# One transfer for each of the q and k stores, and attention rows two batches ahead: a fused attention and channel-mix kernel

## The chip, the cores and the metric

The kernel runs on 1 core of one Trainium2 chip. The metric is the device time of one execution in microseconds; the time before is 6603.83 us, the median of 3 runs (6593.18 to 6608.06).

## The reference, cut to what matters

```python
x = L0_attn_x                                   # 16 x 1024 x 256, float32
x = x + attention(layernorm(x))                 # 8 heads of 32
x = x + channel_mix(layernorm(x))

# attention, for each of 16 x 8 groups (batch, head):
scores = q @ k.T / sqrt(32)                     # 1024 x 1024
threshold = top_k(scores, 512)[..., -1:]
scores = where(scores < threshold, -1e9, scores)
out = softmax(scores) @ v                       # then @ Wo + bo over all heads

# channel mix: x_prev is x shifted by one row
r = sigmoid((mu_r * x + (1 - mu_r) * x_prev) @ W_r.T)
k = (mu_k * x + (1 - mu_k) * x_prev) @ W_k.T
out = r * (square(relu(k)) @ W_v.T)
```

Each row of scores keeps its upper half, so the threshold has to be found exactly, and q and k are each split into three bfloat16 parts (high, middle, low) whose products give the scores nearly in float32.

## The kernel before, in words

There are three stages, one after the other, with the five engines' programs written out by hand and tied by semaphores. Every transfer is issued by SP, in program order: a wait in SP's program holds back every transfer behind it. Each stage is a block of its own, which the next one enters only when all engines have left it.

**Stage one, `project` (from line 70).** It loops over 16 batches, software-pipelined: in iteration b the engines work on batch b+2 (statistics, `row_statistics`), b+1 (normalised rows and their transposes), b (the q, k and v products, `do_p`), b-1 and b-2 (shifts for the threshold search, `do_s`, `do_t`). TensorE multiplies into `p_pj`; ScalarE writes the high part of q (`qp[par][:, 0, ...]`, line 390), VectorE the residue `p_qrest` (line 297), ScalarE the middle part (line 401), GpSimd the low part (line 254); k goes the same way (lines 413, 364, 421, 261). `qp` and `kp` have two buffers. SP then stores the parts to memory in `q_parts` and `k_parts`, in twelve transfers a batch (lines 211 and 219), each one chunk of 4 heads and one part. The rows of x for batch b+2 are loaded by line 201 into one of two buffers; the load stands at the head of SP's iteration b, behind the k stores of iteration b-1. VectorE ends its iteration with the statistics of those rows (line 273), then waits for GpSimd's `p_rstd`, normalises (line 284) and takes the q residues of the next batch.

**Stage two, `attend` (from line 562).** It loops over the 128 groups, again software-pipelined. SP loads each group's parts twice: for the scores (`load_a`, into `qa`, `qb`, `ka`, `kb`, one iteration before use) and again for the distances to the threshold (`load_d`, into `qa2` and so on). Both go through `load` (lines 724 to 731): eight transfers, of which three read parts 0 and 1 of a group (`qa` twice, `ka` once), one reads parts 0 and 2 (`qb`), and four read one part. TensorE makes scores (lines 1233, 1235) and distances (1252, 1254, 1257) and multiplies with v (1268); ScalarE, VectorE and GpSimd search the threshold and take exponents.

**Stage three, `finish` (from line 1291).** It loops over 16 batches. `attention_rows` on VectorE (line 1447) multiplies the attention output `f_a_sum` by the inverse sums `f_a_inv` into `f_aT`; TensorE multiplies by Wo (line 1584); `residual` adds x; then come normalisation, transposes (1573), the mixes on VectorE (1484), TensorE's k products (1607), r and v products (both 1584), the gate product (1504) and the output (1508). `f_a_sum`, `f_a_inv` and `f_aT` have one buffer each. SP's `load(b)` waits until the attention rows of batch b-1 are made (`a_ready`), issues four transfers for a (lines 1381, 1382, 4 heads outermost each), waits for the residual of b-1 and issues x (line 1385); then the output of batch b-2 is stored (line 1389).

## Time and profile before

| | |
|---|---|
| time before, median of 3 | 6603.83 us |
| the profiled execution's own time | 6612.45 us |
| its span | 6610.7 us |
| granted TensorE clock, mean over the span | 0.859 |
| TensorE matmul busy | 4822.6 us, 73% |
| VectorE busy | 4955.3 us, 75% |
| ScalarE busy | 5035.4 us, 76% |
| GpSimd busy | 3470.3 us, 52% |
| bytes moved | 401.65 MB, mean 61 GB/s |

The profiled execution is one of several; its time lies 8.6 us above the median. The busy shares are means over three stages that have different limits, so they say little by themselves: each stage has to be read apart, by what the engines wait for and by what SP's queue is doing. In the rows, SPq is the issuing of a transfer: its length is how long SP was held by it. The DMA share is the mean over the 16 DMA engines, so one that is busy alone shows as 0.06.

### The profile page before, as it was taken

What the parts mean: (1) busy time and instruction counts of PE and PEld (TensorE: products, weight loads), DVE (VectorE), ACT (ScalarE), POOL (GpSimd) and SP (SyncE); (2) the same over time, 40 slices, a digit from 0 to 9 for tenths busy, and PEclk for the clock granted to TensorE, in tenths of its full rate; (3) what the DMA queues carried; (4) which work ended last, traced back from release to release, by engine and by line L of the source; (5) the groups of instructions that cost most, each with busy time, mean ns of one, the idle gap of its engine ahead of it and who ended that gap; (6) DMA issues with size and microseconds to landing.
All of it is one profiled execution on the core that took longest, in us unless ns stands there. A gap on an engine that the chain in (4) does not pass through costs nothing. (4 is left out here: it accounts for less than half of the span.)

```text
span 6610.7 us, 105948 instructions
## 1 busy us (share of the span) xinstructions
PE 4822.6 (73%) x24252; PEld 2277.9 (34%) x24652; DVE 4955.3 (75%) x8051; ACT 5035.4 (76%) x8882; POOL 3470.3 (52%) x6900
## 2 busy tenths in 40 slices
PE   7766377677776776777777777677777677666887
PEld 4443123233332332332333333233333233224666
DVE  6654588787887887877778887778887878765776
ACT  3333689799998998998989999889999899862333
POOL 2222456566665665665666666566656566542322
PEclk9887788888888888888888888888888888887898
DMA  3443111111111111111111111111111111113332
GB/s 127 135 129 120 53 40 53 38 52 50 47 47 46 47 47 46 47 50 43 47 51 53 48 47 47 46 47 50 54 48 47 46 47 47 46 32 110 110 114 76
DMA packets 425704, 401.65 MB, mean 61 GB/s; under 512 B 217329, under 2 KB 284913, under 8 KB 424689
## 3 DMA queue, kind: packets, MB, share of 16 engines
q1 hardware_dynamic: 424688, 391.55, 20.6%
q14 instruction: 798, 6.53, 0.3%
q8 instruction: 218, 3.57, 0.2%
HBM read 288.36 MB, written 102.24 MB: 59 GB/s over the span
## 5 line engine op out<-in xcount | busy, mean ns | idle before, releaser
L946 ACT ACTIVATE sign_out<-Z,tneg 128x1024 bf16<-128x1024 f32 x3072 | 3510.7, 1145 | 256.6 <-DVE Z L1117 197.1
L1117 DVE TENSOR_SCALAR_CACHE_REDUCE Z<-ps_s,shift_in 128x1024 f32<-128x1024 f32 x1024 | 1298.3, 1280 | 662.3 <-PE ps_s L1235 577.0
L806 POOL TENSOR_SCALAR Y<-Z,y_scale,y_bias 128x1024 f32<-128x1024 f32 x1024 | 1387.3, 1363 | 224.1 <-issue 173.2
L969 ACT ACTIVATE PR<-ps_d 128x512 f32<-128x512 f32 x2048 | 1214.2, 593 | 373.6 <-PE ps_m L1268 204.3
L1268 PE MATMUL ps_m<-PR,v_in 128*64 128x512 f32 x4096 | 1165.4, 649 | 349.5 <-ACT PR L969 349.5
L1252 PE MATMUL ps_d<-qa,ka 128*128 128x512 bf16 x1793 | 744.3, 415 | 714.1 <-DVE M L1107 612.7
L1128 DVE MAX8 cand<-Y 128x8 f32<-128x1024 f32 x1024 | 1234.7, 1215 | 0.0
L1233 PE MATMUL ps_s<-ka,qa 128*128 128x512 bf16 x1919 | 850.0, 443 | 279.6 <-DVE Z L1117 164.6
L1254 PE MATMUL ps_d<-qb,kb 128*128 128x512 bf16 x2048 | 872.5, 426 | 89.2 <-ACT PR L969 59.0
L1123 DVE TENSOR_SCALAR Y<-Y 128x1024 int32<-128x1024 int32 x1024 | 778.0, 760 | 187.0 <-POOL Y L806 187.0
L1257 PEld LDWEIGHTS ps_d<-identb,M 128*128 128x128 bf16 x8192 | 706.9, 107 | 602.4 <-issue 208.5
L1235 PE MATMUL ps_s<-kb,qb 128*128 128x512 bf16 x2048 | 879.7, 430 | 22.2 <-issue 19.6
L1257 PE MATMUL ps_d<-identb,M 128*128 128x128 bf16 x8192 | 883.5, 236 | 0.0
L1107 DVE TENSOR_SCALAR M<-Z,thr 128x1024 bf16<-128x1024 f32 x1024 | 700.6, 747 | 132.6 <-POOLq L930 72.3
L1252 PEld LDWEIGHTS ps_d<-qa,ka 128*128 128x128 bf16 x2048 | 211.4, 103 | 1407.0 <-issue 490.4
L946 ACT ACTIVATION_READ_ACCUMULATOR sign_out<-Z,tneg 128x1 f32 x3072 | 602.8, 196 | 0.0
L1233 PEld LDWEIGHTS ps_s<-ka,qa 128*128 128x128 bf16 x2048 | 225.4, 110 | 843.0 <-DVE Z L1117 378.7
L832 POOL TENSOR_SCALAR below<-e 128x8 f32<-128x8 f32 x128 | 30.3, 237 | 912.8 <-DVEq L1181 912.8
L1268 PEld LDWEIGHTS ps_m<-PR,v_in 128*64 128x64 f32 x4096 | 209.3, 139 | 563.8 <-ACT PR L969 483.4
L1414 POOL TENSOR_TENSOR f_x<-f_x,f_bo 128x256 f32<-128x256 f32 x128 | 157.8, 1268 | 254.4 <-DMA f_x<-in_L_attn_x_dram 254.4
L1235 PEld LDWEIGHTS ps_s<-kb,qb 128*128 128x128 bf16 x2048 | 225.3, 110 | 180.8 <-issue 79.3
L441 PE MATMUL p_pj<-p_xT,p_wk 128*128 128x512 f32 x256 | 151.4, 723 | 136.2 <-DVE p_qrest L297 136.2
(173 smaller groups left out, 5488.3 us busy)
## 6 DMA issues: line engine op xcount, KB each, us to landing
qa<-q_parts SPq DMA_DIRECT2D x512, 128.0 KB
ka<-k_parts SPq DMA_DIRECT2D x256, 128.0 KB
ka<-k_parts SPq DMA_DIRECT2D x512, 64.0 KB
qb<-q_parts SPq DMA_DIRECT2D x256, 128.0 KB
kb<-k_parts SPq DMA_DIRECT2D x512, 64.0 KB
q_parts<-p_qp SPq DMA_DIRECT2D x96, 256.0 KB
k_parts<-p_kp SPq DMA_DIRECT2D x96, 256.0 KB
att<-oT SPq DMA_DIRECT2D x256, 66.0 KB
```

What stands on the lines that cost most here:

```text
L806: nc.gpsimd.tensor_scalar(Y[t % YRING][:, :], zo[:, t, :], y_scale[:, t:t + 1], y_bias[:, t:t + 1], ALU.mult, ALU.add).then_inc(y_ready, 1)
L946: nc.scalar.activation(sign_out[t % 2][:, :], source[:, t, :], ACT.Sign, bias=at[:, t:t + 1], scale=BELOW, accum_out=acc[r][:, t:t + 1]).t ...
L969: nc.scalar.activation(PR[j % PRING][:, :], ps_d[j % DB][:, :], ACT.Exp, scale=SCALE).then_inc(exp_done, 1)
L1117: nc.vector.tensor_scalar(zn[:, t, :], ps_s[t % 2][:, :], shift_in[old][:, t:t + 1], None, ALU.add, ALU.max, accum_out=top[:, t:t + 1]).th ...
L1123: nc.vector.tensor_scalar(y, y, TURN_BITS, None, ALU.bitwise_xor).then_inc(turned_y, 1)
L1128: nc.vector.max(cand[:, t, :], Y[t % YRING][:, :]).then_inc(ranked, 1)
L1233: nc.tensor.matmul(ps_s[t % 2][:, s], qa[new][:, t * P:(t + 1) * P], ka[new][:, s], start=True, stop=False)
L1235: last = nc.tensor.matmul(ps_s[t % 2][:, s], qb[new][:, t * P:(t + 1) * P], kb[new][:, s], start=False, stop=True)
L1252: nc.tensor.matmul(ps_d[j % DB][:, :], ka2[par][:, t * P:(t + 1) * P], qa2[par][:, s], start=True, stop=False)
L1254: nc.tensor.matmul(ps_d[j % DB][:, :], kb2[par][:, t * P:(t + 1) * P], qb2[par][:, s], start=False, stop=False)
L1257: last = nc.tensor.matmul(ps_d[j % DB][:, i * P:(i + 1) * P], M[:, nh * (T // NB) + i, t * P:(t + 1) * P], identb[:, :], start=False, stop ...
L1268: last = nc.tensor.matmul(ps_m[h * COLS:(h + 1) * COLS, :], v_in[par][:, t, :], PR[(NB * t + h) % PRING][:, :], start=(t == 0), stop=(t == ...
```

## The change

Three things change.

In stage one the parts lie as chunk, part, row inside a partition (`[P, CH, PARTS, N]` instead of `[P, PARTS, CH, N]`), and in memory as head, dimension, part, row instead of head, part, dimension, row. One transfer stores all parts of q of a batch, and one those of k. The k store of batch b-1 moves into iteration b, behind the load of x and ahead of the shift.

In stage two the same loads read from the new layout: two parts of a group are no longer one block of 64 rows.

In stage three VectorE makes the attention rows of batch b+2 between the normalisation and the gate products of batch b, instead of those of batch b+1 at its start; the rows of batch 1 are made ahead of the loop.

```diff
-        qp = two(sb, "p_qp", [P, PARTS, CH, N], BF16)
-        kp = two(sb, "p_kp", [P, PARTS, CH, N], BF16)
+        qp = two(sb, "p_qp", [P, CH, PARTS, N], BF16)
+        kp = two(sb, "p_kp", [P, CH, PARTS, N], BF16)
...
-        STORES = 16 * CH * PARTS
+        STORES = 16
...
                 if do_p and do_stats:
                     sp.wait_ge(xn_ready, b + 1)
                     sp.dma_start(xt[par][:, :, :], x[b + 2].rearrange("(t p) d -> p t d", p=P)).then_inc(x_loaded[par], 16)
+                if do_s:
+                    sp.wait_ge(k_low, b)
+                    sp.wait_ge(k_mid, b)
+                    sp.dma_start(ks[b - 1].rearrange("c h d i n -> (h d) c (i n)"),
+                                 kp[old][:, :, :, :].rearrange("p c i n -> p c (i n)")).then_inc(k_stored[old], 16)
                 if do_t:
...
                 if do_p:
                     sp.wait_ge(q_low, b + 1)
                     sp.wait_ge(q_mid, b + 1)
-                    for c in range(CH):
-                        for i in range(PARTS):
-                            sp.dma_start(qs[b, c, :, i, :, :], qp[par][:, i, c, :]).then_inc(q_stored[par], 16)
+                    sp.dma_start(qs[b].rearrange("c h d i n -> (h d) c (i n)"),
+                                 qp[par][:, :, :, :].rearrange("p c i n -> p c (i n)")).then_inc(q_stored[par], 16)
...
-                    sp.wait_ge(k_low, b + 1)
-                    sp.wait_ge(k_mid, b + 1)
-                    for c in range(CH):
-                        for i in range(PARTS):
-                            sp.dma_start(ks[b, c, :, i, :, :], kp[par][:, i, c, :]).then_inc(k_stored[par], 16)
...
-                    nc.gpsimd.tensor_tensor(qp[par][:, 2, :, :], qrest[:, :, :], qp[par][:, 1, :, :],
+                    nc.gpsimd.tensor_tensor(qp[par][:, :, 2, :], qrest[:, :, :], qp[par][:, :, 1, :],
...
-            def batch(b, more=True):
-
-                if more:
-                    attention_rows(b + 1)
+            def batch(b, more=True, rows=True):
+
                 for i in (1, 0):
...
                 if more:
                     normalise(b + 1)
+                if rows:
+                    attention_rows(b + 2)
...
-            over_batches(dve, batch, ahead=True)
+            attention_rows(1)
+            batch(0)
+            with dve.Fori(1, B - 2) as b:
+                batch(b)
+            batch(B - 2, rows=False)
+            batch(B - 1, more=False, rows=False)
...
-    qs = nc.dram_tensor("q_parts", [B, CH, GH, PARTS, HD, N], BF16, kind="Internal").ap()
-    ks = nc.dram_tensor("k_parts", [B, CH, GH, PARTS, HD, N], BF16, kind="Internal").ap()
+    qs = nc.dram_tensor("q_parts", [B, CH, GH, HD, PARTS, N], BF16, kind="Internal").ap()
+    ks = nc.dram_tensor("k_parts", [B, CH, GH, HD, PARTS, N], BF16, kind="Internal").ap()
...
-    attend(nc, qs.rearrange("b c h i d n -> (b c h) i d n"), ks.rearrange("b c h i d n -> (b c h) i d n"),
+    attend(nc, qs.rearrange("b c h d i n -> (b c h) i d n"), ks.rearrange("b c h d i n -> (b c h) i d n"),
```

SP's queue in stage one, batches 0 and 1, before (x is the load of rows, `q_parts` and `k_parts` are the stores; x6 is six equal rows):

```order
L201 DMA p_x<-in_L_attn_x_dram 128x8x256
L211 DMA q_parts<-p_qp 4x32x1024 x6
L213 DMA v_rows<-p_va 128x8x256
L219 DMA k_parts<-p_kp 4x32x1024 x6
L201 DMA p_x<-in_L_attn_x_dram 128x8x256
```

The same place now:

```order
L202 DMA p_x<-in_L_attn_x_dram 128x8x256
L215 DMA q_parts<-p_qp 128x2x3072
L218 DMA v_rows<-p_va 128x8x256
L202 DMA p_x<-in_L_attn_x_dram 128x8x256
L206 DMA k_parts<-p_kp 128x2x3072
```

The k store has moved behind the next load of x, and both stores have 128 rows outermost instead of 4.

SP's queue in stage two, the loads of one group, before (sizes are of the tile filled; the digit in `qa0` is the buffer):

```order
L724 DMA qa0<-q_parts 64x1024
L725 DMA qa0<-q_parts 64x1024
L726 DMA ka0<-k_parts 64x1024
...
L728 DMA ka0<-k_parts 32x1024
L729 DMA qb0<-q_parts 64x1x1024
```

The same place now:

```order
L724 DMA qa0<-q_parts 64x1x1024
L725 DMA qa0<-q_parts 64x1x1024
L726 DMA ka0<-k_parts 64x1x1024
...
L728 DMA ka0<-k_parts 32x1024
L729 DMA qb0<-q_parts 64x1x1024
```

Nothing moved, but the three loads of parts 0 and 1 now have the form that the load of parts 0 and 2 had all along: an access that can't be merged into 64 rows, two parts outermost on the side of the memory.

VectorE in stage three, batch 0 up to the loop, before (`f_aT` are the attention rows, `f_mix` the mixes):

```order
L1447 TENSOR_TENSOR f_aT<-f_a_sum,f_a_inv 128x512 x4
L1484 SCALAR_TENSOR_TENSOR f_mix<-f_hT,f_mu,f_prev 128x1024 x4
L1457 TENSOR_TENSOR f_x<-f_x,f_pj 128x512 x4
...
L1495 TENSOR_TENSOR f_kact<-f_kact,f_pj 128x512 x4
L1473 TENSOR_SCALAR f_xn<-f_x,f_mv,f_rstd 128x256 x8
L1504 TENSOR_TENSOR f_res<-f_gate,f_pj 128x512 x4
L1508 TENSOR_TENSOR f_res<-f_res,f_x_kept 128x2048
```

The same place now:

```order
L1493 TENSOR_TENSOR f_kact<-f_kact,f_pj 128x512 x4
L1473 TENSOR_SCALAR f_xn<-f_x,f_mv,f_rstd 128x256 x8
L1447 TENSOR_TENSOR f_aT<-f_a_sum,f_a_inv 128x512 x4
L1504 TENSOR_TENSOR f_res<-f_gate,f_pj 128x512 x4
L1508 TENSOR_TENSOR f_res<-f_res,f_x_kept 128x2048
```

The four attention-row products now stand ahead of the gate products, and the next batch begins with the mixes.

## Rows read from the trace of the kernel before

**Rows 1.** Busy time by stretch: length, engines' busy us (instructions), PEclk, DMA share, GB/s.

```profile
0.00:677.00 677.00, 456.10 (x2096) 277.53 (x2112) 379.19 (x896) 224.96 (x285) 159.10 (x70) 0.84 0.39 126
677.00:5942.00 5265.00, 3855.44 (x20096) 1610.33 (x20480) 4146.27 (x6416) 4599.46 (x8321) 3126.45 (x6682) 0.86 0.17 47
5942.00:6610.70 668.70, 511.11 (x2060) 390.03 (x2060) 429.89 (x739) 211.02 (x276) 184.75 (x148) 0.87 0.34 104
```

**Rows 2.** Timeline of SP's queue, stage one: start us, us, what is issued.

```profile
325.07 18.57 SPq L219 DMA_DIRECT2D k_parts<-p_kp  x6
344.29 1.75 SPq L201 DMA_DIRECT2D p_x<-in_L_attn_x_dram  x1
```

**Rows 3.** Busy time by stretch, while k and q pieces move, and while x does.

```profile
295.00:297.00 2.00, 2.00 (x12) 1.22 (x12) 0.69 (x2) 2.00 (x2) 0.00 (x0) 1.00 0.27 100
...
307.00:309.00 2.00, 2.00 (x11) 1.77 (x10) 1.10 (x4) 0.00 (x0) 0.00 (x0) 1.00 1.00 337
```

**Rows 4.** Line 201, who waited for it: us in total, times.

```profile
  DVE p_bst L273: 53.6, 11
```

**Rows 5.** Timeline of VectorE, the q residues of batches 0 and 13.

```profile
57.70 2.71 DVE L297 SCALAR_TENSOR_TENSOR p_qrest<-p_pj,p_bq,p_qp 128x512 f32<-128x512 f32 x4
...
569.94 2.71 DVE L297 SCALAR_TENSOR_TENSOR p_qrest<-p_pj,p_bq,p_qp 128x512 f32<-128x512 f32 x4
```

**Rows 6.** VectorE's last work in stage one; landing times of the shifts, line 204.

```profile
628.77 0.23 DVE L335 TENSOR_SCALAR p_sq<-p_ps_s 128x64 f32<-128x64 f32 x1 [0.69 <-PE p_ps_s L523]
...
DMA to landing us min/median/max: 5.2/11.4/12.9
```

**Rows 7.** Stage two: a stretch behind a qb load; timeline of first scores and distances' loads.

```profile
3041.50:3042.00 0.50, 0.00 (x0) 0.00 (x0) 0.50 (x2) 0.50 (x2) 0.00 (x0) 0.50 0.14 46
...
699.99 0.59 PE L1233 MATMUL ps_s<-ka,qa 128*128 128x512 bf16 x1 [71.26 <-DMA shift_in<-shifts]
...
5767.26 0.51 SPq L724 DMA_DIRECT2D qa<-q_parts  x1
...
5809.89 0.38 PE L1252 MATMUL ps_d<-qa,ka 128*128 128x512 bf16 x1 [0.92 <-DVE M L1107]
```

**Rows 8.** Stage three: SP's output stores; DMA by stretch; a piece of the chain of waits.

```profile
6122.67 0.39 SPq L1389 DMA_DIRECT2D out_dram<-f_res  x1
...
6497.85 0.39 SPq L1389 DMA_DIRECT2D out_dram<-f_res  x1
...
6124.00:6126.00 2.00, 0.00 (x0) 0.00 (x0) 2.00 (x3) 2.00 (x3) 2.00 (x3) 0.50 1.04 347
6134.00:6136.00 2.00, 2.00 (x10) 1.70 (x9) 0.77 (x2) 0.00 (x0) 0.00 (x0) 1.00 0.25 100
...
5956.56 24.89 DMA f_a_inv<-rsum
```

**Rows 9.** Stage three: timeline around one batch's end, line 1484's durations, two chain pieces.

```profile
5981.46 2.50 DVE L1447 TENSOR_TENSOR f_aT<-f_a_sum,f_a_inv 128x512 f32<-128x512 f32 x4 [29.41 <-DMA f_a_inv<-rsum]
...
6119.77 2.72 DVE L1508 TENSOR_TENSOR f_res<-f_res,f_x_kept 128x2048 f32<-128x2048 f32 x1
...
6122.41 4.61 DVE L1447 TENSOR_TENSOR f_aT<-f_a_sum,f_a_inv 128x512 f32<-128x512 f32 x4
6122.58 1.90 ACT L1532 COPY f_x_kept<-f_x 128x2048 f32<-128x2048 f32 x1 [0.82 <-DVE f_res L1508]
...
6124.39 4.26 ACT L1536 ACTIVATE f_prev<-f_hT,f_omu 128x1024 f32<-128x1024 f32 x4
...
6127.16 8.71 PE L1584 MATMUL f_pj<-f_wo,f_aT 128*128 128x256 f32 x32 [6.02 <-DVE f_aT L1447]
...
L1484 DVE SCALAR_TENSOR_TENSOR f_mix<-f_hT,f_mu,f_prev x64: 1270/1280/1751, 6013.2 to 6580.2; 128x1024 f32<-128x1024 f32 x64
...
6135.88 6.87 PE f_pj L1607 x16
6142.74 13.83 PE f_pj L1584 x64
```

More of the change, by code:

```diff
@@ L197, in iteration @@
                 do_stats, do_x, do_p, do_s, do_t = stages(b, steady)
+                old = 1 - par
                 if do_p and do_stats:
@@ L260, in iteration @@
                     wait(pool, k_stored[par], before(b, par, STORES))
-                    nc.gpsimd.tensor_tensor(kp[par][:, 2, :, :], krest[:, :, :], kp[par][:, 1, :, :],
+                    nc.gpsimd.tensor_tensor(kp[par][:, :, 2, :], krest[:, :, :], kp[par][:, :, 1, :],
                                             ALU.subtract).then_inc(k_low, 1)
@@ L296, in q_left @@
                     dve.wait_ge(q_high, U * b + u + 1)
-                    nc.vector.scalar_tensor_tensor(qrest[:, g, s], pj[u][:, :], bq_col[:, g:g + 1], qp[par][:, 0, g, s],
+                    nc.vector.scalar_tensor_tensor(qrest[:, g, s], pj[u][:, :], bq_col[:, g:g + 1], qp[par][:, g, 0, s],
                                                    ALU.add, ALU.subtract).then_inc(q_rest, 1)
@@ L354, in iteration @@
                         dve.wait_ge(w_done, U * (b - 1) + u + 1)
-                        nc.vector.tensor_tensor(prod[:, g, s], pj[u][:, :], qp[old][:, 0, g, s],
+                        nc.vector.tensor_tensor(prod[:, g, s], pj[u][:, :], qp[old][:, g, 0, s],
                                                 ALU.mult).then_inc(w_taken, 1)
@@ L363, in iteration @@
                         dve.wait_ge(k_high, CH * b + g + 1)
-                        nc.vector.scalar_tensor_tensor(krest[:, g, :], kT[:, g, :], kneg[:, g:g + 1], kp[par][:, 0, g, :],
+                        nc.vector.scalar_tensor_tensor(krest[:, g, :], kT[:, g, :], kneg[:, g:g + 1], kp[par][:, g, 0, :],
                                                        ALU.add, ALU.subtract).then_inc(k_rest, 1)
@@ L389, in iteration @@
                         act.wait_ge(q_done, U * b + u + 1)
-                        nc.scalar.activation(qp[par][:, 0, g, s], pj[u][:, :], ACT.Identity,
+                        nc.scalar.activation(qp[par][:, g, 0, s], pj[u][:, :], ACT.Identity,
                                              bias=bq_col[:, g:g + 1]).then_inc(q_high, 1)
@@ L400, in iteration @@
                     act.wait_ge(q_rest, U * (b + 1))
-                    nc.scalar.copy(qp[par][:, 1, :, :], qrest[:, :, :]).then_inc(q_mid, 1)
+                    nc.scalar.copy(qp[par][:, :, 1, :], qrest[:, :, :]).then_inc(q_mid, 1)
                 if do_x:
@@ L412, in iteration @@
                     for g in range(CH):
-                        nc.scalar.activation(kp[par][:, 0, g, :], kT[:, g, :], ACT.Identity,
+                        nc.scalar.activation(kp[par][:, g, 0, :], kT[:, g, :], ACT.Identity,
                                              bias=kneg[:, g:g + 1]).then_inc(k_high, 1)
@@ L420, in iteration @@
                     act.wait_ge(k_rest, CH * (b + 1))
-                    nc.scalar.copy(kp[par][:, 1, :, :], krest[:, :, :]).then_inc(k_mid, 1)
+                    nc.scalar.copy(kp[par][:, :, 1, :], krest[:, :, :]).then_inc(k_mid, 1)
             run(act, iteration)
@@ L480, in turn_k @@
                         last = nc.tensor.transpose(tp[u % 2][:, 0:D].bitcast(BF16)[:, i * P:(i + 1) * P],
-                                                   kp[old][:, 0, k, t * P:(t + 1) * P], identb[:, :])
+                                                   kp[old][:, k, 0, t * P:(t + 1) * P], identb[:, :])
                     last.then_inc(k_turned, 1)
@@ L515, in weighted @@
                         bank_free(u)
-                    nc.tensor.matmul(pj[u][:, :], cm[:, g, :], qp[old][:, 0, g, s], start=True, stop=True).then_inc(w_done, 1)
+                    nc.tensor.matmul(pj[u][:, :], cm[:, g, :], qp[old][:, g, 0, s], start=True, stop=True).then_inc(w_done, 1)
                 def head_sums():
```

## The prediction, made blind

> **What bounds the kernel now.** Read the stages first, then each stage's queue and waits, then the chain of waits.
>
> The busy times by stretch cut the span at the first instruction of each stage: 677 us of projections, 5265 us of attention, 669 us for the end [rows 1]. The middle stage moves 47 GB/s and no engine is full; the first and the last move 126 and 104 GB/s.
>
> In the first stage look at SP's queue, not at an engine. In one batch the six k pieces keep SP from 325.07 for 18.57 us, and x goes out only behind them, at 344.29 [rows 2]. While q or k pieces move, 0.27 of the DMA engines are busy at 100 GB/s; while x and v move, all are, at 337 GB/s [rows 3]. So each narrow piece runs on about 4 of 16 engines, and its access has 4 heads outermost (4x32x1024 in the order); x and v have 128 outermost. The queue is the bound: x sits behind k, and VectorE waits for x 53.6 us in 11 batches [rows 4]. The same queue makes the tail: VectorE's last work starts at 628.77, yet stage two begins only at 677 [rows 1, 6].
>
> In the last stage the chain of waits is TensorE's from batch to batch. Stores of the output at 6122.67 and 6497.85 are ten batches apart, 37.52 us each [rows 8]. TensorE stands 6.02 us before the Wo products, waiting for f_aT [rows 9].
>
> **The change, part by part.**
>
> *Stores of q and k.* Twelve narrow pieces of 0.26 MB (12 x 2.6 us at 100 GB/s = 31 us) become two stores of 1.57 MB with 128 outermost. By the x and v row they run at 229 to 337 GB/s, about 5 to 7 us each. The traffic of a batch, 3.15 MB of q and k and 2.10 MB of x and v, then takes 16 to 23 us. VectorE's residue of q starts at 57.70 in batch 0 and at 569.94 in batch 13 [rows 5]: 512.24 us less the 53.6 of waits is 458.6 over 13, a period of 35.3 us set by the engines. 23 is under 35.3, so the queue is no longer the bound and the 53.6 us go.
>
> *x ahead of k.* In SP's order x now follows v of the batch before, some 34 us before its statistics. Queued behind the moved k store are the shift, q and v stores; k's wait is for GpSimd's last k part, which comes while q is still being split, so nobody waits for them: each buffer is reused two batches later. Zero of its own, since wide stores alone would nearly do it; without them x ahead would still be worth something (rival 3).
>
> *Tail.* After 629.0 only the last shift remains: 0.4 for ScalarE and 0.4 to issue it, then 5.2 to 12.9 us to land [rows 6], and about 2 to leave the block. The k store is issued by 625 and ends by 632. So stage two begins at 637 to 645 on the old scale instead of 677: 32 to 40 us; I take 40, since the 5.2 belongs to the emptiest queue. Strided access of ScalarE, VectorE and GpSimd to qp and kp leaves element counts as they are; the nearest row for a strided operand is none, so I bound it by 0 and 0.3 us a batch and take 0. First stage: -53.6 - 40 = -94 (bounds -100 to -75).
>
> *Loads of q and k.* This is the side that pays. qa (twice) and ka used to read two parts that lay together, 64 rows outermost; now the parts are 3 rows apart, and the access is like that of qb, two outermost. After a qb load only 0.14 of the engines are busy, at 46 GB/s [rows 7]: 131 KB in 2.8 us. A group has 8 such loads instead of 2: 23 us of narrow traffic (at 46 GB/s), up to 30 if the pair gives 36, in a period of 5265/128 = 41.1 us. The loads for distances are issued from 5767.26 and first read at 5809.89, 42.6 us later [rows 7]; those for scores are issued earlier still. It is hidden, with over 10 us left. If the cover were gone, each us costs 128. At the start it is bare: the first scores begin at 699.99 waiting for a load [rows 7]; three loads go from about 0.6 us (wide) to 2.8, 6.6 us, of which the old queue hid some. I take +3 (0 to 8).
>
> The Trainium skill, page "DMA: Bandwidth & Descriptors", section "Why a DMA increments its semaphore by 16 and not by 1", says the number of DMA engines is the largest up to 16 that divides the slowest dimension of both sides. By that rule the stores go from 4 to 16 and these loads from 16 to 2, so it speaks for one half of the change and against the other. The trace agrees on both kinds (0.27 and 0.14 busy). At that page's 27 GiB/s an engine a load of 131 KB on two takes about 2.3 us, an estimate from the page; the sum would stay where it is.
>
> *Attention rows two batches ahead.* VectorE's four f_aT products move from before the mix to before the output products. TensorE's Wo products can start right behind its transposes. What is late next? The mix. From the end of the output product: copy of x2 1.90, half of 4.26 for prev, four mixes of 1.28, TensorE 6.87 + 13.83, output 2.72 [rows 9], and one residual and one gate product, 0.68 each (a quarter of the 2.71 for q's residues, of the same shape [rows 5]). That is 1.90 + 2.13 + 5.12 + 20.70 + 2.72 + 1.36 = 33.9, and eight handovers that I estimate at 0.1: 34.7. TensorE now idles before the k products instead: it ran the Wo products in 8.71 us after the 6 us idle, and the granted clock was 0.50, the lower level of 1.2 GHz, before them [rows 8, 9]; 32 equal ones take half of 13.83, 6.9. If the clock falls in the new gap of about 4 us, add up to 1.7. Engine period 34.7 to 36.4.
>
> But there is a second loop. a_sum and a_inv also have 4 outermost: 2.10 MB at 100 GB/s (0.25 busy) [rows 8] is 21 us, and the first one took 24.89 [rows 8]. Their issue used to wait for f_aT, and they had until the next batch's start. Now they are issued right behind the output store and are needed half a batch later. Loop: the store (347 GB/s) [rows 8] holds all engines until about 4.2 after its batch ends, loads 21 to 25, landing 0.5, f_aT 2.50 to 4.61 [rows 8, 9], four gate products 2.7, output 2.72: 33.6 to 39.7, middle 36.6. Two loops near 35.5 and 36.6; x's load, queued behind a, gives residual_bias 3 us less than 10 of slack, not a third. I take a period of 35.8, nearer the lower end, since the loads now start with the queue already running. 14 batches (1 to 14) x (37.52 - 35.8) = -24.
>
> The Trainium skill, page "SBUF — State Buffer", section "Who interferes with whom", says a VectorE operation with both inputs in SBUF contends with GpSimd's reads. The rows show the size: f_aT took 2.50 with GpSimd idle and 4.61 beside its bias additions [rows 9]. By the rule f_aT costs 2.1 less here if x lands after a, which moves the second loop, not the first.
>
> **Sum.** -94 + 3 - 24 = -115. The profiled execution took 6612.45, so 6497; the median shown is 6603.83, 8.6 lower, which gives 6489. I predict 6490.
>
> **Rivals.**
>
> 1. *Late attention rows.* The second loop wins at its upper end, 37.5 to 39.7. For: 0.25 busy and 24.89 us. Against: 24.89 contains the queue's start. Then the last stage gives 0 to +30 and the total is 6603.8 - 91 + 15 = 6528, from 6513 to 6543.
> 2. *Slower: the attention stage waits for its narrow loads.* It decides where 8 loads plus the rest exceed the period of 41.1, that is above 4.7 us a load where the row says 2.8. For: two engines carry everything. Against: 46 GB/s. At 5.5 us a load, 44 + 4 = 48 us a group: +7 x 128 = +900, 7390; even at 4.9, over 100 us and slower than before.
> 3. *The new stores stay narrow*, so the change doesn't do what it says. Then q and k take 31 us and x and v 5 more on those engines: period 37 instead of 39.4, -31, no tail, total 6603.8 - 31 + 3 - 24 = 6552. Against: v, also a store with 128 outermost, is wide.
> 4. *A little of the cover goes in attention* (a slow group's loads, code fetched over the same DMA engines): 0.1 to 0.3 us a group, 6505 to 6530.
>
> **How the numbers follow.** Forecast 0.58, rival 1 0.22, rival 4 0.12, rival 3 0.04, rival 2 0.04. The forecast's own range is 6465 to 6510: first stage -100 to -75, last -45 to -10. Adding most of rivals 1 and 4, 6460 to 6532. A change under 0.2% (13 us) can't be told from none here; faster 0.95, same 0.01, slower 0.04.
>
> **What would show it.** The k store and q store each with all DMA engines busy; no wait of VectorE for x from batch 2 on; stage two beginning near 583; spacing of q's residue near 35.3. SP's queue in attention spread over some 25 us a group, with group period unchanged; first scores 3 us later after the block's start. In the last stage no wait of TensorE for f_aT but one of some 4 us before the k products, and either no wait of f_aT for a_inv (forecast) or one of several us in every batch (rival 1). It would be wrong if the period of a group grew, or if x still waited.

## The result

The changed kernel takes 6489.39 us (median of 4 runs, 6484.15 to 6493.86), the kernel before 6599.62 us beside it (4 runs, 6593.18 to 6608.06): a ratio of 0.983, 95% interval 0.9815 to 0.9849. That is 1.7% less time, with an interval clear of 1. The forecast was 6490 us. The total is right; its parts are not all right: the last stage gained a third of what was forecast, and the attention stage's trace moved the other way.

The profiled execution of the changed kernel took 6486.04 us (span 6484.3), against 6612.45 us before. The busy time by stretch, cut again at the first instruction of each stage (length, engines' busy us, granted TensorE clock, DMA share, GB/s), answers to [rows 1]:

```profile
0.00:575.76 575.76, 454.49 (x2112) 275.33 (x2112) 378.25 (x896) 224.58 (x285) 159.14 (x70) 0.90 0.42 148
575.76:5822.89 5247.13, 3895.21 (x20480) 1604.34 (x20480) 4155.30 (x6416) 4594.84 (x8321) 3118.53 (x6683) 0.86 0.16 47
5822.89:6484.30 661.41, 518.31 (x2060) 384.05 (x2060) 386.80 (x739) 211.11 (x276) 147.77 (x148) 0.87 0.35 105
```

The engines' busy times hardly moved, but the lengths did: 101.3 us less in the first stage, 17.9 in the second, 7.2 in the last, 126.4 in all between these two executions. The medians are 110.2 us apart; the profiled execution of before took 13 us more than its median, that of the changed kernel 3 us less.

**First stage.** SP's queue in one batch (start, us, what is issued) answers to [rows 2]:

```profile
328.64 0.43 SPq L202 DMA_DIRECT2D p_x<-in_L_attn_x_dram  x1
337.25 0.37 SPq L206 DMA_DIRECT2D k_parts<-p_kp  x1
357.31 0.39 SPq L215 DMA_DIRECT2D q_parts<-p_qp  x1
```

Where k took 18.57 us of the queue in six pieces, its one store takes 0.37. While it moves, 0.73 of the DMA engines are busy at 300 GB/s, and while q and v move all are, at 396 GB/s. That is near the wide row of [rows 3], not the narrow one:

```profile
337.00:341.00 4.00, 0.65 (x1) 0.50 (x2) 4.00 (x11) 0.00 (x0) 0.22 (x1) 0.60 0.73 300
...
358.00:362.00 4.00, 4.00 (x20) 3.50 (x19) 3.48 (x6) 0.30 (x1) 0.00 (x0) 1.00 1.01 396
```

The residues of q that VectorE takes in iterations 0 and 13 (they belong to batches 1 and 14, and so do the ones of [rows 5]), VectorE's last work of the stage and GpSimd's first work of stage two answer to [rows 5, 6]:

```profile
57.67 2.71 DVE L297 SCALAR_TENSOR_TENSOR p_qrest<-p_pj,p_bq,p_qp 128x512 f32<-128x512 f32 x4
...
515.10 2.71 DVE L297 SCALAR_TENSOR_TENSOR p_qrest<-p_pj,p_bq,p_qp 128x512 f32<-128x512 f32 x4
...
571.50 0.23 DVE L335 TENSOR_SCALAR p_sq<-p_ps_s 128x64 f32<-128x64 f32 x1 [0.68 <-PE p_ps_s L523]
...
575.76 0.21 POOL L774 MEMSET identb<- 128x128 bf16 x1 [7.95 <-POOLq L73]
```

The period is (515.10 - 57.67) / 13 = 35.2 us instead of 39.4, and from VectorE's last work to stage two are 4.0 us instead of 48.1.

**Last stage.** VectorE's timeline over one batch; what an instruction waited before it began stands in brackets:

```profile
6127.92 0.69 DVE L1493 TENSOR_TENSOR f_kact<-f_kact,f_pj 128x512 f32<-128x512 f32 x1
...
6133.02 2.67 DVE L1473 TENSOR_SCALAR f_xn<-f_x,f_mv,f_rstd 128x256 f32<-128x256 f32 x8
6142.31 2.50 DVE L1447 TENSOR_TENSOR f_aT<-f_a_sum,f_a_inv 128x512 f32<-128x512 f32 x4 [6.62 <-DMA f_a_inv<-rsum]
6144.73 2.48 DVE L1504 TENSOR_TENSOR f_res<-f_gate,f_pj 128x512 f32<-128x512 f32 x4
6147.30 2.81 DVE L1508 TENSOR_TENSOR f_res<-f_res,f_x_kept 128x2048 f32<-128x2048 f32 x1
6154.23 4.87 DVE L1482 SCALAR_TENSOR_TENSOR f_mix<-f_hT,f_mu,f_prev 128x1024 f32<-128x1024 f32 x4 [4.12 <-ACT f_prev L1541]
6159.02 2.48 DVE L1457 TENSOR_TENSOR f_x<-f_x,f_pj 128x512 f32<-128x512 f32 x4
```

The k activations and the normalisation are done by 6135.7; then VectorE stands 6.62 us until f_a_inv lands, makes the rows, and then takes the four v products without a further wait (one row of four f_res). Only after the addition can the mixes begin, behind 4.12 us for prev. TensorE in the same batch; the Wo products no longer wait, the k products do, where [rows 9] had it the other way:

```profile
6147.66 7.07 PE L1589 MATMUL f_pj<-f_wo,f_aT 128*128 128x256 f32 x32
6159.75 9.40 PE L1612 MATMUL f_pj<-f_mix,f_wT 128*128 128x512 f32 x16 [5.02 <-DVE f_x L1457]
```

The profile's chain of waits (the work that ended last, followed back), one turn of it:

```profile
6142.31 0.17 DVE f_aT L1447
...
6147.30 2.82 DVE f_res L1508
6150.14 0.05 SPq L1389
6150.29 0.40 SPq L1389
...
6154.17 25.13 DMA f_a_inv<-rsum
6179.41 0.17 DVE f_aT L1447
```

This turn is rival 1's loop: store, loads, rows, gate products, addition, 37.1 us. The chain passes through such a load nine times in the 16 batches. In the others it goes over TensorE, as here from one addition to the next:

```profile
6184.39 2.83 DVE f_res L1508
...
6196.85 9.63 PE f_pj L1612 x16
6206.48 10.37 PE f_pj L1589 x48
...
6221.61 2.82 DVE f_res L1508
```

In that batch the two loops meet within 0.3 us: f_aT began at 6216.63, after 6.21 us of waiting for f_a_inv, and the product that the chain names ended at 6216.85, while the gate products could start only behind f_aT, at 6219.04. So the chain alone doesn't decide between the two loops. The waits point at the loads, since VectorE waits for f_a_inv in all 16 batches, and the experiments below settle it. Stores of the output at 6001.48 and 6373.61 are ten batches apart, 37.21 us each, against 37.52 [rows 8]. VectorE waits for f_a_inv 127.4 us in all; before it waited 38.5 us, in 2 waits.

### The profile page after: what moved, and what is told of

The parts are those of the page before. It is cut to its first block and busy times, and to the rows that moved or that the text cites. A ratio compares the mean times of both kernels' runs of the same rounds, so it can differ in the third digit from the quotient of the medians.

```text
span 6484.3 us, 106007 instructions
## 1 busy us (share of the span) xinstructions
PE 4868.0 (75%) x24652; PEld 2263.7 (35%) x24652; DVE 4920.3 (76%) x8051; ACT 5030.5 (78%) x8882; POOL 3425.4 (53%) x6900
## 5 line engine op out<-in xcount | busy, mean ns | idle before, releaser
L1117 DVE TENSOR_SCALAR_CACHE_REDUCE Z<-ps_s,shift_in 128x1024 f32<-128x1024 f32 x1024 | 1298.2, 1280 | 606.4 <-PE ps_s L1235 535.4
L1252 PE MATMUL ps_d<-qa,ka 128*128 128x512 bf16 x2048 | 873.2, 426 | 755.5 <-DVE M L1107 622.5
L1268 PE MATMUL ps_m<-PR,v_in 128*64 128x512 f32 x4096 | 1150.0, 641 | 349.6 <-ACT PR L969 349.6
L1233 PE MATMUL ps_s<-ka,qa 128*128 128x512 bf16 x2048 | 886.1, 433 | 247.8 <-DVE Z L1117 163.7
L1235 PE MATMUL ps_s<-kb,qb 128*128 128x512 bf16 x2048 | 864.0, 422 | 0.0
L1414 POOL TENSOR_TENSOR f_x<-f_x,f_bo 128x256 f32<-128x256 f32 x128 | 120.8, 980 | 266.1 <-DMA f_x<-in_L_attn_x_dram 266.1
L1254 PEld LDWEIGHTS ps_d<-qb,kb 128*128 128x128 bf16 x2048 | 214.1, 105 | 98.6 <-issue 17.8
```

The costliest lines, as they stand in the source:

```text
L1117: nc.vector.tensor_scalar(zn[:, t, :], ps_s[t % 2][:, :], shift_in[old][:, t:t + 1], None, ALU.add, ALU.max, accum_out=top[:, t:t + 1]).th ...
L1233: nc.tensor.matmul(ps_s[t % 2][:, s], qa[new][:, t * P:(t + 1) * P], ka[new][:, s], start=True, stop=False)
L1235: last = nc.tensor.matmul(ps_s[t % 2][:, s], qb[new][:, t * P:(t + 1) * P], kb[new][:, s], start=False, stop=True)
L1252: nc.tensor.matmul(ps_d[j % DB][:, :], ka2[par][:, t * P:(t + 1) * P], qa2[par][:, s], start=True, stop=False)
L1254: nc.tensor.matmul(ps_d[j % DB][:, :], kb2[par][:, t * P:(t + 1) * P], qb2[par][:, s], start=False, stop=False)
L1268: last = nc.tensor.matmul(ps_m[h * COLS:(h + 1) * COLS, :], v_in[par][:, t, :], PR[(NB * t + h) % PRING][:, :], start=(t == 0), stop=(t == ...
```

## Experiments

All lengths below are from each run's trace. "First" is the begin of stage two (its first memset), "second" runs from its first load to the last stage's first DMA, "last" from there to the end; the 13 us between "first" and "second" are stage two's start, before its first load. The batch period of the last stage is the mean over its middle batches. Ratios are to the kernel before, run beside each on the same chip. Each diff is cut to what matters, and is against the kernel that its text names.

| kernel | first | second | last | period | median | ratio (95%) |
|---|---|---|---|---|---|---|
| before | 677.1 | 5252.1 | 668.6 | 37.5 | 6599.6 | 1 |
| changed | 575.8 | 5234.2 | 661.4 | 37.2 | 6489.4 | 0.983 (0.9815-0.9849) |
| changed, again | 578.0 | 5234.7 | 662.9 | 37.1 | 6491.7 | 0.984 (0.9818-0.9867) |
| stores only | 576.6 | 5240.3 | 669.1 | 37.5 | 6497.5 | 0.984 (0.9823-0.9857) |
| rows only | 666.4 | 5232.1 | 665.1 | 37.4 | 6589.9 | 0.9985 (0.9972-0.9997) |
| order only | 628.6 | 5249.2 | 672.5 | 37.7 | 6555.4 | 0.993 (0.9910-0.9946) |
| prev first, on before | 665.9 | 5243.4 | 666.9 | 37.5 | 6597.2 | 1.0005 (0.9991-1.0019) |
| a loads split | 576.6 | 5230.4 | 628.6 | 35.8 | 6454.5 | 0.979 (0.9775-0.9809) |
| a loads first | 577.1 | 5231.3 | 647.6 | 35.9 | 6470.9 | 0.982 (0.9800-0.9840) |
| prev first | 575.7 | 5237.0 | 659.7 | 37.3 | 6488.3 | 0.984 (0.9822-0.9856) |
| a first + prev first | 577.7 | 5241.7 | 583.8 | 31.6 | 6412.9 | 0.972 (0.9705-0.9743) |
| split + both | 576.4 | 5230.5 | 563.1 | 31.6 | 6387.3 | 0.968 (0.9660-0.9708) |
| wide stage-two loads | 576.6 | 5254.9 | 665.6 | 37.4 | 6499.9 | 0.984 (0.9827-0.9861) |
| split + both + wide loads | 576.6 | 5248.8 | 562.4 | 31.6 | 6402.2 | 0.970 (0.9686-0.9713) |

### The change taken apart

**Wide stores, old order.** The layout and the two wide stores, with k's store behind v's as before, and the last stage as before. Against the changed kernel, without the lines of the last stage:

```diff
-                if do_s:
-                    sp.wait_ge(k_low, b)
-                    sp.wait_ge(k_mid, b)
-                    sp.dma_start(ks[b - 1]...).then_inc(k_stored[old], 16)
...
                     sp.dma_start(vs[b]...).then_inc(v_stored[par], 16)
+                    sp.wait_ge(k_low, b + 1)
+                    sp.wait_ge(k_mid, b + 1)
+                    sp.dma_start(ks[b]...).then_inc(k_stored[par], 16)
```

> The kernel before with the new layout of the parts and one store each for q and k, but SP's order as it was (x, shift, q, v, k of the same batch), and the attention rows of the last stage where they were. Theory A (the narrow stores alone held SP, and the order adds nothing once they are wide): the first stage is as short as with the whole change, its last VectorE instruction to stage two's first memset at 575 to 579 us instead of 677.09, so about -100 us; the x load is issued some 9 us later in each batch but still lands at least 7 us before the batch statistics need it, with no wait of VectorE for p_x. Theory B (the order carries part of it): VectorE waits for p_x in most batches, and the first stage ends 10 us or more later than with the whole change, at 586 us or later. On stage two this run is a test as well: if its 17.9 us less came with the layout of the parts, it is 12 to 20 us shorter here too; if it is the spread of single executions, it can be anything within 10 us of the kernel before. Time by A: 6480 to 6500 us; by B: 6495 to 6540 us.

Theory A. The first stage ends at 576.6, the period of the residues is 35.2 us, and VectorE's wait for x is down to the first load:

```profile
DVE p_bst L272 <- DMA p_x<-in_L_attn_x_dram: 6.4, 1, 6.4
```

In the queue the x load now follows k's store at once, 10 us later than in the changed kernel:

```profile
338.09 0.37 SPq L217 DMA_DIRECT2D k_parts<-p_kp  x1
338.67 0.40 SPq L202 DMA_DIRECT2D p_x<-in_L_attn_x_dram  x1
...
363.75 2.70 DVE L272 BATCH_NORM_STATS2 p_bst<-p_x 128x6 f32<-128x256 f32 x8
```

Its statistics begin 25 us after its issue, so the order adds nothing once the stores are wide. The time, 6497.5 us, is in theory A's range too.

**New order, narrow stores.** On the kernel before: x ahead of the k store of the batch before, all else as it was:

```diff
+                if do_s:
+                    sp.wait_ge(k_low, b)
+                    sp.wait_ge(k_mid, b)
+                    for c in range(CH):
+                        for i in range(PARTS):
+                            sp.dma_start(ks[b - 1, c, :, i, :, :], kp[1 - par][:, i, c, :])...
...
-                    sp.wait_ge(k_low, b + 1)
-                    sp.wait_ge(k_mid, b + 1)
-                    for c in range(CH):
-                        for i in range(PARTS):
-                            sp.dma_start(ks[b, c, :, i, :, :], kp[par][:, i, c, :])...
```

> The kernel before with SP's new order in the first stage alone (x ahead of the k store of the batch before), the stores of q and k still six narrow transfers each. Theory A (SP's own queue is what sets the period: per batch 12 to 13 us for q, 2 to 3 for v, 15 to 19 for k, 2 for x, 5 for the shift, 37 to 41 us in all): VectorE no longer waits for p_x, but waits appear for the stores of q and k on POOL instead, and the first stage gets 0 to 15 us shorter; time 6585 to 6600 us. Theory B (the 53.6 us of waits for p_x were the cost, and go with the order): the first stage is 45 to 55 us shorter, 6545 to 6555 us.

Theory B: the stage is 48 us shorter than in the trace of before, and 38 and 37 us shorter than in the two other runs with the first stage unchanged. VectorE's work keeps a period of 35.6 us, almost that of the wide stores. What theory A left out is slack: with x ahead, VectorE's waits for it are down to 11.0 us in 4, and no engine waits for a store of q or k in this trace, since these have two buffers. The queue falls behind the engines and pays at the end. VectorE's last work here and stage two's first are 51 us apart, and SP is still busy with these issues:

```profile
577.26 0.22 DVE L336 TENSOR_SCALAR p_sq<-p_ps_s 128x64 f32<-128x64 f32 x1 [0.65 <-PE p_ps_s L524]
...
583.82 13.50 SPq L217 DMA_DIRECT2D q_parts<-p_qp  x6
597.37 2.41 SPq L219 DMA_DIRECT2D v_rows<-p_va  x1
599.88 15.64 SPq L207 DMA_DIRECT2D k_parts<-p_kp  x6
615.56 7.39 SPq L210 DMA_DIRECT2D shifts<-p_shift  x2
```

So the narrow stores cost two separable things. Nearly all the waits for x (some 50 us) go with either edit; the tail goes with wide stores alone (43 to 51 us in the four traces with narrow stores, 4 to 5 in those with wide ones). The two edits together (575.8 and 578.0) are worth no more than the stores alone (576.6).

**Attention rows alone.** The last stage's VectorE order of the changed kernel on the kernel before:

```diff
-                if more:
-                    attention_rows(b + 1)
...
+                if rows:
+                    attention_rows(b + 2)
...
```

> The kernel before with the attention rows of the last stage made two batches ahead, and nothing else. The trace after the change has 37.17 us from one out store to the next where the kernel before has 37.52, so theory A (the rows are worth the same with or without the other part) expects 0.3 to 0.4 us a batch, the last stage 5 to 8 us shorter, VectorE waiting about 16 times for f_a_inv, and a median of 6590 to 6596 us. Theory B (in the changed kernel something from outside the stage held it back) expects a period of 35.8 us and 24 us less. Stage two is then unchanged in code and in its inputs' layout: if the 17.9 us less belong to the layout, stage two here is as long as before to within 5 us.

Theory A in kind: 16 waits for f_a_inv, and 0.9985 of the time of before, an interval that ends just short of 1. The period is 37.4, only 0.1 us less where A had 0.3 to 0.4.

```profile
DVE f_aT L1447 <- DMA f_a_inv<-rsum: 124.9, 16, 29.3
```

Moving the rows shortens the last stage by 3.5 us here, and by 7.7 us between "stores only" and the changed kernel; 24 was forecast.

### What holds the last stage

The turn of the chain shown above gives two places to cut the load loop: make the loads faster, or let them start before the store.

**a loads head by head.** On the changed kernel, 16 transfers of 32 rows in place of 4 of 4 heads:

```diff
-                for c in range(CH):
-                    sp.dma_start(a_sum[:, c, :], att[b, c * GH:(c + 1) * GH, 0:HD, :]).then_inc(a_loaded, 16)
-                    sp.dma_start(a_inv[:, c, :], ...
+                for h in range(H):
+                    c, s = h // GH, slice(h % GH * HD, (h % GH + 1) * HD)
+                    sp.dma_start(a_sum[s, c, :], att[b, h, 0:HD, :]).then_inc(a_loaded, 16)
+                    sp.dma_start(a_inv[s, c, :], rsum[b, h:h + 1, :].broadcast_to([HD, N])).then_inc(a_loaded, 16)
...
-                dve.wait_ge(a_loaded, 16 * 2 * CH * (b + 1))
+                dve.wait_ge(a_loaded, 16 * 2 * H * (b + 1))
```

> The changed kernel with the loads of a_sum and a_inv of the last stage made head by head, 32 rows of 1024 each: 16 transfers a batch instead of 4. Theory A (the loop of the a loads is what holds the period at 37.17 us: from their first issue at 6151.22 to the rows at 6179.41 are 28.2 us, and VectorE waits 6.3 to 6.6 us for f_a_inv in each batch): the wait for f_a_inv goes in all but the first batches. Then the chain right behind it decides. In the trace after the change the v products end at 6145.56, the four f_res follow the rows from 6144.73 and the addition ends at 6150.11; with the rows made at 6135.7 the addition could end at about 6149.0, and ScalarE's copy of x, the prev activations, the mixes, the residual and the k products wait for it in turn. So the period becomes 36.0 to 36.2 us, the stage 13 to 17 us shorter, the time 6470 to 6480 us. Theory B (the four wide-looking loads are slowed by the bytes they move, not by being few): the wait for f_a_inv stays above 4 us a batch and the period at 37.

Theory A. While they move, all DMA engines are busy, at 246 GB/s, not a quarter of them at 100 as in [rows 8]:

```profile
6126.00:6135.00 9.00, 5.35 (x20) 3.77 (x19) 7.16 (x8) 3.90 (x4) 0.00 (x0) 0.83 1.05 246
```

This is what the rule on the slowest dimension would have (the Trainium skill, page "DMA: Bandwidth & Descriptors", section "Why a DMA increments its semaphore by 16 and not by 1"): 4 outermost gives four DMA engines, 32 gives sixteen. Only the first wait for f_a_inv is left (14.2 us), and the period is 35.8 us. The time fell 35 us, 15 us more than expected: I had counted the period alone, but the first loads of the stage are bare, and their wait fell as well.

**a loads ahead of the store.** On the changed kernel, the same four loads, issued when their buffers come free:

```diff
             with sp.Fori(2, B - 1) as b:
-                load(b)
+                load_x(b)
+                load_a(b + 1)
                 store(b - 2)
```

> The changed kernel with the four a loads of the last stage left as they are, but issued ahead of the out store in SP's queue (order x load, a loads, store). Theory A (after the change the a buffers are free at 6144.8 us, but SP waits for f_res until 6150.3 with the a loads behind it): the loads start 6 us earlier in each batch, VectorE's wait of 6.3 us for f_a_inv goes to 0 to 1 us, and the period falls to the chain behind it, 36.0 to 36.5 us: 10 to 17 us less, 6472 to 6480 us. Theory B (the a loads go no faster since they now run beside the x load and the store): the wait stays above 4 us and the period above 36.9 us.

The loads now start at 6133.06, the store follows at 6143.72, and in the middle batches the rows wait for nothing (3 waits for f_a_inv are left, 42.6 us). VectorE waits for TensorE's v products instead. This is theory A, at 6470.9 us one below its range:

```profile
6130.40 2.49 DVE L1456 TENSOR_TENSOR f_aT<-f_a_sum,f_a_inv 128x512 f32<-128x512 f32 x4
6135.31 0.69 DVE L1513 TENSOR_TENSOR f_res<-f_gate,f_pj 128x512 f32<-128x512 f32 x1 [2.42 <-PE f_pj L1598]
...
5999.98 0.41 SPq L1392 DMA_DIRECT2D out_dram<-f_res  x1
...
6358.79 0.41 SPq L1392 DMA_DIRECT2D out_dram<-f_res  x1
```

Ten batches in 358.8 us: 35.9. Two different cuts of the load loop end at the same 35.8 to 35.9 us, so this is the loop behind it. It is the engine loop that the prediction put at 34.7 to 36.4.

**prev ahead of the copy.** That engine loop goes from the addition to ScalarE's copy of x, which must not overwrite what the addition reads, then prev, the mixes, the residual, the k products. prev needs nothing of the copy:

```diff
-                act.wait_ge(y_taken, 4 * b + 4)
-                wait(act, res_ready, b)
-                nc.scalar.copy(x2_kept[:, :, :], x2[:, :, :]).then_inc(kept, 1)
                 act.wait_ge(x_copied, 4 * b + 4)
...
+                act.wait_ge(y_taken, 4 * b + 4)
+                wait(act, res_ready, b)
+                nc.scalar.copy(x2_kept[:, :, :], x2[:, :, :]).then_inc(kept, 1)
```

> The changed kernel with one reordering on ScalarE in the last stage: the four prev activations ahead of the copy of x to f_x_kept, which waits for the addition of the batch before. Theory A (loop of the a loads: store waits for the addition, the loads behind it take 28.2 us, rows 2.5, f_res and addition 5.3, some 37.0 in all): the period stays at 37.0 to 37.3 us, the time within 5 us of the changed kernel. Theory B (the chain addition, copy, prev, mix, residual, k products sets the period, and the a loads only end beside it): the period falls by 2 to 3.6 us and the time to 6440 to 6462 us. Either way TensorE's idle time ahead of the k products gets shorter if the mixes come earlier.

Theory A: nothing moves while the a loads hold the period. The same edit on the kernel before, where the rows and the mixes stand back to back on VectorE:

> The kernel before with the prev activations ahead of the copy of x on ScalarE in the last stage, and nothing else. Theory A (in the kernel before VectorE makes the attention rows and the mixes back to back at the start of each batch, 4.6 and 5.8 us, and these, not prev, are what TensorE and the residual wait for): the period falls by no more than 0.6 us from 37.52, the time is 6588 to 6602 us. Theory B (the chain copy, prev, mix bounds the kernel before as it does the changed one): the period falls by 1.5 us or more, the time to 6578 us or less.

Theory A again: its median ratio is 1.0005, its period 37.5.

**Both cuts.** The last two diffs together, a loads ahead of the store and prev ahead of the copy:

> The changed kernel with both edits in the last stage: a loads ahead of the out store, and prev ahead of the copy on ScalarE. Theory A (two loops of nearly the same length, the a loads' 37.0 us and the chain over the copy 36.0 us): only with both cut does the period fall clearly. The prev activations can begin at 6148.5 instead of 6152.0, the mixes end 3.5 us earlier, and the period comes to 32.5 to 34.0 us, the stage 45 to 65 us shorter, the time 6425 to 6445 us. If TensorE's idle time of 5 us ahead of the k products falls to 2 us or less, these products should run at the full granted clock, some 7.1 us instead of 9.3 us, which is part of the lower end. Theory B (one of the two alone carries it): the period is that of the better of the two single edits.

Theory A, and more than it: 31.6 us a batch, 6412.9 us. Alone the edits gave about 20 and 2 us; together 78. The mixes wait 1.96 us for prev where they waited 4.12, TensorE waits 1.49 us instead of 5.02, and its k products take 7.13 us instead of 9.40:

```profile
6129.71 4.87 DVE L1491 SCALAR_TENSOR_TENSOR f_mix<-f_hT,f_mu,f_prev 128x1024 f32<-128x1024 f32 x4 [1.96 <-ACT f_prev L1547]
...
6135.23 7.13 PE L1620 MATMUL f_pj<-f_mix,f_wT 128*128 128x512 f32 x16 [1.49 <-DVE f_x L1466]
```

With the split loads as well, all three diffs on the changed kernel:

> The changed kernel with three edits in the last stage: a loads head by head (16 of 32 x 1024), issued ahead of the out store, and prev ahead of the copy on ScalarE. With the first and third together but the loads still four a batch, the period was 31.6 us and VectorE waited for f_a_inv only at the start (28.7 us longest). Theory A (the period is now set by TensorE and VectorE alone): it stays 31.5 to 31.7 us, and only the start of the stage gains, where the first loads of all are waited for: head by head that wait was 14.2 us instead of 28.8 us, so the stage is 13 to 20 us shorter than with two edits, the time 6392 to 6402 us. Theory B (the a loads still end close to the period's limit): the period falls below 31 us too, the time below 6390 us.

6387.3 us, 0.968 of the kernel before: the period stays, and the waits for f_a_inv fall from 44.6 us (4) to 14.5 us (1). The period is theory A's; the time came 5 us below A's range and is one that B allowed. This is the fastest version of the study, some 100 us under the changed kernel.

### Stage two's 17.9 us

The forecast was +3 us, the trace said -17.9. The changed kernel once more:

> The changed kernel once more, beside the kernel before on the same chip. If stage two's 17.9 us between the two traces was the spread of single executions, its length is now anywhere within 5228 to 5256 us; the last stage is 658 to 667 us with a period of 37.0 to 37.5 us, the first stage ends at 575 to 578 us, and the median is 6484 to 6500 us. If stage two is really faster in the changed kernel, it is again within 5 us of 5234 us.

5234.7 us, which fits both readings. The four traces with the old layout of the parts (before, rows only, order only, prev first on before) have 5252.1, 5232.1, 5249.2 and 5243.4; the eight with the new layout and its narrow loads 5230.4 to 5241.7. The means are 5244 and 5235. "Rows only" runs stage two unchanged and has 5232.1, inside the range of the new layout, so at least the larger part of the 17.9 us is the spread of single executions: over this work single runs of the kernel before lie between 6574.6 and 6618.4 us. Whether the 9 us between the means are real is not shown.

**Stage two's loads made wide.** On the changed kernel, one part at a time, 32 rows, which makes 12 loads a group instead of 8:

```diff
-                sp.dma_start(q_a[0:64, :], q[0:2]).then_inc(loaded, 16)
-                sp.dma_start(q_a[64:128, :], q[0:2]).then_inc(loaded, 16)
-                sp.dma_start(k_a[0:64, :], k[0:2]).then_inc(loaded, 16)
+                for i in range(2):
+                    sp.dma_start(q_a[i * HD:(i + 1) * HD, :], q[i]).then_inc(loaded, 16)
+                    sp.dma_start(q_a[64 + i * HD:64 + (i + 1) * HD, :], q[i]).then_inc(loaded, 16)
+                    sp.dma_start(k_a[i * HD:(i + 1) * HD, :], k[i]).then_inc(loaded, 16)
...
-                sp.dma_start(q_b[0:64, :], q[0:3:2]).then_inc(loaded, 16)
+                for i in range(2):
+                    sp.dma_start(q_b[i * HD:(i + 1) * HD, :], q[2 * i]).then_inc(loaded, 16)
```

> The changed kernel with the four two-part loads of stage two (q[0:2] twice, k[0:2], q[0] with q[2]) each made as two loads of one part of 32 x 1024: 12 loads a group instead of 8, each of them 32 rows. Theory A (the narrow loads are hidden: SP's queue has slack of 15 us or more in a period of 41): stage two the same to within 5 us, 6484 to 6494 us. Theory B (SP's wait for its narrow loads delays the augmented rows, which follow behind them in the queue): stage two 10 to 30 us shorter, 6460 to 6480 us. SP's time on the loads of a group is in any case shorter, since each of the two-part loads held the queue for about 2.5 to 3.4 us.

SP now issues each load in 0.3 to 0.5 us, where single ones had held the queue for 3.35:

```profile
716.91 0.32 SPq L727 DMA_DIRECT2D ka<-k_parts  x1
717.29 0.40 SPq L728 DMA_DIRECT2D ka<-k_parts  x1
```

and in the changed kernel:

```profile
721.81 3.35 SPq L727 DMA_DIRECT2D ka<-k_parts  x1
725.20 0.42 SPq L728 DMA_DIRECT2D ka<-k_parts  x1
```

Yet stage two is 5254.9 us, the longest of all, in an execution that took 12 us more than its kernel's median. Neither theory had it longer, so the same edit was made on the fastest version:

> The changed kernel with the three edits in the last stage (a loads head by head, ahead of the store, prev ahead of the copy), and with stage two's two-part loads made one part at a time, 32 x 1024 each, 12 a group. Without that last edit the median was 6387.3 us, 0.9684 of the kernel before, with stage two at 5230.5 us from its first load to the last stage's first. With the wide loads alone on the changed kernel stage two took 5254.9 us, where eight other runs with the narrow ones took 5230.4 to 5241.7 us. Theory A (that was the spread of single executions, since the loads are hidden either way): stage two 5228 to 5245 us, the ratio 0.967 to 0.970. Theory B (loads that are brief and wide cost the engines something that the slow, narrow ones don't): stage two is 5248 us or more, and the ratio 0.970 to 0.973, some 10 to 25 us slower than with three edits.

Theory B: 5248.8 us, and 6402.2 us (6394.55 to 6406.36) where the version without it had 6384.6 to 6389.57. The runs don't overlap, but they were made on two chips; the ratios to the kernel before, each on its own chip, are 0.970 and 0.968, and their intervals overlap. ScalarE's wait for the distances stands out, here with the wide loads on the changed kernel,

```profile
ACT PR L971 <- PE ps_d L1259: 192.6, 182, 8.2
```

and in the changed kernel itself:

```profile
ACT PR L969 <- PE ps_d L1257: 141.2, 140, 9.2
```

VectorE waits more for the scores too (562.2 against 535.4 us, although its longest single wait, that at the stage's start, is 7 us shorter). So the wide loads gain nothing here and are probably the dearer: stage two is 18 and 21 us longer in two pairs of traces, the medians are 11 and 15 us higher, some 10 us by the ratios. What does it, their width, their number (12 for 8) or something else, was not isolated.

## Why the prediction was right, and where not

- **Waits for x, -53.6: right.** VectorE's last work came 57.3 us earlier than in the trace of before, and 49.5 and 51.6 us earlier than in the two other traces of the old first stage; the period is 35.2 against the forecast 35.3 set by the engines. That the order is worth nothing of its own, and that x ahead would be worth something without the wide stores, both showed.
- **Tail, -40: right in kind, 4 us short.** 48.1 us shrank to 4.0 (in the two other traces of the old stage the tail is 2.9 and 5.5 us shorter than in that of before). I gave the shift's store 5.2 us to land, the least of [rows 6]; with the wide stores its median is 2.2. The minimum of a busy queue is no floor for an empty one. With it the first stage gave 101.3 against the trace of before, where the forecast said 94. But other runs of the old first stage end at 666, 11 us before that trace, so only some 90 are sure.
- **New loads of attention, +3: right at the start, and hidden after it.** The first scores now come 27.3 us after the stage's begin instead of 22.9 (+4.4):

```profile
603.05 0.59 PE L1233 MATMUL ps_s<-ka,qa 128*128 128x512 bf16 x1 [31.58 <-DMA shift_in<-shifts]
```

  The rest of the stage did not grow. The -17.9 us of its trace had no term, and "rows only" shows that most of it is spread. That wide loads there could be slower was in no rival, and rival 2 had the sign the other way.
- **Last stage, -24: wrong; it gave 7.2.** The failing step is "I take a period of 35.8, nearer the lower end, since the loads now start with the queue already running". The engine loop was right: with the load loop cut it is 35.8 to 35.9, inside 34.7 to 36.4. The load loop is 37.1, in the upper half of its 33.6 to 39.7. Its terms by the chain: 0.2 and 3.9 us from the addition's end to the last load's issue, 25.1 for this load (forecast 21 to 25), and 7.9 from there for the rows, the four gate products and the addition. The queue that already ran did not help (24.89 us for the first load of [rows 8], 25.13 here); the loads' 2.10 MB at the 100 GB/s of [rows 8] are 21 us, and x's load begins beside them at 6161.66. Of two loops the longer one counts, so the value to take was the load loop's own, 36.6 to 37, not a point below its middle: that would have given -7 to -13.
- **The clock after the new idle time: right in kind, and dearer than said.** TensorE now waits 5.0 us ahead of the k products, the granted clock over 6155 to 6165 was 0.66 (the levels are 0.50 and 1.00 of 2.4 GHz), and the products took 9.4 us instead of 6.87: 2.5, where I had said up to 1.7.
- **f_aT without GpSimd beside it: right**, 2.50 us in place of 4.61.
- **Rival 1** had 0.22 and described what happened in the last stage: a wait of f_aT for a_inv in every batch. Its price of 0 to +30 did not come, since its period, 37.5 to 39.7, began above the real 37.1.
- **Rivals 2 to 4** did not come.

That the total was met to 1 us is luck. Between the two traces the forecast's sum was -115 and the measured one -126.4: the first stage gave 7 us more than forecast, stage two 21 more, the last stage 17 less. The trace of before was itself slow, by 13 us against its median, and its first stage is 11 us longer than in the two other traces of that code. The stated range, 6465 to 6510, is also narrower than the bounds of its own terms added up, 6459 to 6527.

## What to carry to other kernels

Find every loop that can set a period and take the longest at its own value; a transfer's place in its queue belongs to its loop. Here four loads stood behind a store that waited for work they did not need, and an activation behind a copy that waited for the same addition: reordering either alone gave at most 20 us, reordering both gave 78. A narrow transfer on a queue costs twice, once where a later transfer is awaited and once at the stage's end; and where narrow loads are hidden, making them wide may gain nothing.

## What the runs showed of the hardware that I had not expected

- A store of 32 KB (the shift) landed 2.2 us after its issue (median) among wide stores. Among narrow ones its median was 11.4 us in the kernel before [rows 6], and 10.2 to 11.4 in three other traces, with 3.4 as the least of all.
- Twelve wide, brief loads a group in place of eight, in a stage whose loads were hidden, went with a stage 18 and 21 us longer in two pairs of traces (5248.8 and 5254.9 us against 5230.5 and 5234.2), with 49 and 51 us more of ScalarE's waits for TensorE. Why is open.
- With narrow stores and x ahead of them, SP's queue ended 51 us after VectorE's last work, though no engine had waited for a store of q or k; it shows only where stage two waits for all to leave stage one.
